# The first batch's q and k split, stored and stacked ahead of the other batches' projections

## The diff under test

Only the first two chunks (the first batch) go through the old full split on ACT and DVE. Their k is stored by SP, their q by POOL, and unit 0's stacks are issued right behind. Chunks 2 and 3 are projected ahead of unit 0's items; chunks 4 to 7 are projected between those items (after items 7, 9, 11 and 13), in banks 0 to 3, with DVE's remainders after the maxima 8, 10, 12 and 14. For chunks 2 to 7 the last remainder moves from DVE to POOL, which also issues all their stores, and ACT takes v out for all chunks in DVE's place. The scratch `rest` is doubled, the weights and the first tokens are loaded ahead of the masks, and two of the four clears of sq and sk move from POOL to DVE and are written as f32.

```diff
-        rest = view([P, 2, 512])
+        rest = [view([P, 2, 512]) for p in range(2)]
...
+        NCH = 2 * B
+        ONE = 16 * PARTS
+        AMONG = {2 * n + 1: n for n in range(4, NCH)}
+
+        def proj_bank(n, i):
+
+            return banks[:, 3 * n + i if n < 2 else (3 * (n - 2) + i) % 4, :]
+
+        def proj_before(n, i):
+
+            m = 3 * (n - 2) + i - 4
+            return divmod(m + 4, 3) if m < 0 else (m // 3 + 2, m % 3)
...
-            for dst, src in ((wqkv[:, :], a["w_qkv"]), (ident[:, :], a["ident"]), (pe_[:, 0, 0:P], a["mask_qk"]),
-                             (pe_[:, 1, 0:P], a["mask_kq"])):
+            e.dma_start(wqkv[:, :], a["w_qkv"]).then_inc(s_wq, 16)
+
+            def tokens(n):
+                e.dma_start(xT[:, n, :], a["xT"][:, n * 512:(n + 1) * 512]).then_inc(s_xT[n], 16)
+            for n in range(2):
+                tokens(n)
+            for dst, src in ((ident[:, :], a["ident"]), (pe_[:, 0, 0:P], a["mask_qk"]), (pe_[:, 1, 0:P], a["mask_kq"])):
                 e.dma_start(dst, src).then_inc(s_w, 16)
-
-            for n in range(2 * B):
-                e.dma_start(xT[:, n, :], a["xT"][:, n * 512:(n + 1) * 512]).then_inc(s_xT[n], 16)
-
-            def store(b, p):
-                e.wait_ge(s_q2, 2 * (2 * b + p) + 2)
-                e.wait_ge(s_q3, 2 * (2 * b + p) + 2)
-                for w, dst in ((0, q_dst), (1, k_dst)):
-                    if w == 0 and b:
-                        continue
-                    for r in range(PARTS):
-                        e.dma_start(dst[b, r, :, :, p * 512:(p + 1) * 512],
-                                    qk3[p][w][:, r, :]).then_inc(s_sc[p], 16)
+            for n in range(2, NCH):
+                tokens(n)
+
+            def store_k(n):
+                e.wait_ge(s_q2, 2 * n + 2)
+                e.wait_ge(s_q3, 2 * n + 2)
+                for r in range(PARTS):
+                    e.dma_start(k_dst[0, r, :, :, n * 512:(n + 1) * 512], qk3[n][1][:, r, :]).then_inc(s_sk[n], 16)
...
-            for b in range(B):
-                for p in range(2):
-                    store(b, p)
-                if b == 1:
-                    e.wait_ge(s_init, 9)
-                    for p in range(2):
-                        e.wait_ge(s_sc[p], 16 * 6)
-                if b in (1, 2):
-                    stacks(0, 0, b - 1)
+            for n in range(2):
+                store_k(n)
+            e.wait_ge(s_init, 9)
+            for half in range(2):
+                e.wait_ge(s_sc[half], ONE)
+                e.wait_ge(s_sk[half], ONE)
+                stacks(0, 0, half)
...
-            e.wait_ge(s_w, 16 * 4)
-
-            def chunk(b, p, first):
-
-                e.wait_ge(s_xT[2 * b + p], 16)
-                if not first:
-                    n = 2 * b + p - 1
-                    e.wait_ge(s_r1, 2 * n)
-                    e.wait_ge(s_v, n)
+            e.wait_ge(s_wq, 16)
+
+            def bank_free(n, i):
+                if n >= 2:
+                    n_, i_ = proj_before(n, i)
+                    if i_ < 2:
+                        e.wait_ge(s_r1, 2 * n_ + i_ + 1)
+                    else:
+                        e.wait_ge(s_v, n_ + 1)
+
+            def chunk(n):
+                e.wait_ge(s_xT[n], 16)
                 for w in range(2):
-                    nc.tensor.matmul(banks[:, 4 * p + w, :], wqkv[:, w * C:(w + 1) * C], xT[:, 2 * b + p, :],
+                    bank_free(n, w)
+                    nc.tensor.matmul(proj_bank(n, w), wqkv[:, w * C:(w + 1) * C], xT[:, n, :],
                                      start=True, stop=True).then_inc(s_proj, 1)
+                bank_free(n, 2)
                 for t in range(4):
-                    mm_ = nc.tensor.matmul(banks[:, 4 * p + 2, t * P:(t + 1) * P], xT[:, 2 * b + p, t * P:(t + 1) * P],
+                    mm_ = nc.tensor.matmul(proj_bank(n, 2)[:, t * P:(t + 1) * P], xT[:, n, t * P:(t + 1) * P],
                                            wqkv[:, 2 * C:3 * C], start=True, stop=True)
                 mm_.then_inc(s_proj, 1)
-            for p in range(2):
-                chunk(0, p, True)
-            for b in range(1, B):
-                for p in range(2):
-                    chunk(b, p, False)
-            e.wait_ge(s_r1, 4 * B)
-            e.wait_ge(s_v, 2 * B)
+            for n in range(4):
+                chunk(n)
+            e.wait_ge(s_r1, 4)
+            e.wait_ge(s_v, 2)
...
+                if k + 2 in AMONG:
+                    chunk(AMONG[k + 2])
             turn_max(0)
+            e.wait_ge(s_r1, 2 * NCH)
+            e.wait_ge(s_v, NCH)
...
-            def chunk(b, p, first):
-                n = 2 * b + p
+            def take_v(n):
+                b, p = divmod(n, 2)
+                e.wait_ge(s_proj, 3 * n + 3)
+                nc.scalar.copy(
+                    vnat[:, 4 * b:4 * b + 4, 4 * p:4 * p + 4, :].rearrange("p j t c -> p t j c"),
+                    proj_bank(n, 2).rearrange("p (t j c) -> p t j c", t=4, j=4)).then_inc(s_v, 1)
+
+            def chunk(n):
                 for w in range(2):
                     e.wait_ge(s_proj, 3 * n + w + 1)
-                    if not first:
-                        e.wait_ge(s_sc[p], 16 * PARTS * (b + 1))
-                        if w == 0 and not (isinstance(b, int) and b == 1):
-                            e.wait_ge(s_sq[p], 16 * PARTS * (b - 1))
-                    nc.scalar.copy(qk3[p][w][:, 0, :], banks[:, 4 * p + w, :]).then_inc(s_q1, 1)
+                    if n >= 2:
+                        e.wait_ge(s_sc[n % 2], ONE * (n - n % 2 - 1))
+                        e.wait_ge(s_sk[n % 2], ONE)
+                    nc.scalar.copy(qk3[n % 2][w][:, 0, :], proj_bank(n, w)).then_inc(s_q1, 1)
+                if n >= 2:
+                    take_v(n)
                 for w in range(2):
                     e.wait_ge(s_r1, 2 * n + w + 1)
-                    nc.scalar.copy(qk3[p][w][:, 1, :], rest[:, w, :]).then_inc(s_q2, 1)
-            for p in range(2):
-                chunk(0, p, True)
-            for p in range(2):
-                chunk(1, p, False)
-            with_loop(e, 2, B, lambda b: [chunk(b, p, False) for p in range(2)])
+                    nc.scalar.copy(qk3[n % 2][w][:, 1, :], rest[n % 2][:, w, :]).then_inc(s_q2, 1)
+                if n < 2:
+                    take_v(n)
+            for n in range(NCH):
+                chunk(n)
...
+            for x in (sq[0], sk[0]):
+                nc.vector.memset(x.rearrange("p h t -> p (h t)").bitcast(F32), 0.0).then_inc(s_init, 1)
+            e.wait_ge(s_w, 16 * 3)
...
-            def chunk(b, p, first):
-                n = 2 * b + p
+            def remainder(n):
                 for w in range(2):
                     e.wait_ge(s_q1, 2 * n + w + 1)
-                    if not (first and p == 0):
-                        e.wait_ge(s_q3, 2 * n + w - 1)
-                        e.wait_ge(s_q2, 2 * n + w - 1)
-                    nc.vector.tensor_tensor(rest[:, w, :], banks[:, 4 * p + w, :], qk3[p][w][:, 0, :], ALU.subtract)\
-                        .then_inc(s_r1, 1)
-                e.wait_ge(s_proj, 3 * n + 3)
-                nc.vector.tensor_copy(
-                    vnat[:, bass.ds(4 * b, 4), 4 * p:4 * p + 4, :].rearrange("p j t c -> p t j c"),
-                    banks[:, 4 * p + 2, :].rearrange("p (t j c) -> p t j c", t=4, j=4)).then_inc(s_v, 1)
+                    if n >= 2:
+                        e.wait_ge(s_q2, 2 * (n - 2) + w + 1)
+                        if n < 4:
+                            e.wait_ge(s_q3, 2 * (n - 2) + w + 1)
+                        else:
+                            e.wait_ge(s_q4, 2 * (n - 4) + w + 1)
+                    nc.vector.tensor_tensor(rest[n % 2][:, w, :], proj_bank(n, w), qk3[n % 2][w][:, 0, :],
+                                            ALU.subtract).then_inc(s_r1, 1)
+
+            for n in range(2):
+                remainder(n)
...
+            for n in range(2, 4):
+                remainder(n)
...
+                if k + 1 in AMONG:
+                    remainder(AMONG[k + 1])
...
-                nc.gpsimd.memset(sq[p], 0.0).then_inc(s_init, 1)
-                nc.gpsimd.memset(sk[p], 0.0).then_inc(s_init, 1)
                 nc.gpsimd.memset(va[p], 1.0).then_inc(s_init, 1)
+            for x in (sq[1], sk[1]):
+                nc.gpsimd.memset(x.rearrange("p h t -> p (h t)").bitcast(F32), 0.0).then_inc(s_init, 1)
...
-            for n in range(2, 2 * B):
-                b, p = divmod(n, 2)
-                e.wait_ge(s_q2, 2 * n + 1)
-                e.wait_ge(s_q3, 2 * n + 1)
-                for r in range(PARTS):
-                    e.dma_start(q_dst[b, r, :, :, p * 512:(p + 1) * 512], qk3[p][0][:, r, :]).then_inc(s_sq[p], 16)
-            e.wait_ge(s_v, 2 * B)
...
+            def store(n, w, dst):
+                b, p = divmod(n, 2)
+                for r in range(PARTS):
```

(46 more changed lines are left out.)

## The computation

```python
qkv = x @ w_qkv                                   # x: 4 x 1024 x 128
q, k, v = split(qkv); 16 heads of width 8
scores = einsum('bhqd,bhkd->bhqk', q, k) / sqrt(8)
weights = softmax(where(causal, scores, -inf))
out = einsum('bhqk,bhkd->bhqd', weights, v)
x = layernorm(x + out @ w_out)
...
```

## Baseline

| | |
|---|---|
| median of 3 runs | 1420.18 us (1419.89 to 1421.44) |
| the profiled execution: its time, its span | 1420.47 us, 1418.7 us |
| busy over the span | PE 88%, DVE 68%, ACT 46%, POOL 33% |
| busy from 40 to 50 us | PE 6.68, DVE 9.00, ACT 2.29, POOL 3.89 us |
| busy from 50 to 60 us | PE 8.44, DVE 8.97, ACT 0, POOL 0 us |
| stores of q issued by POOL, issue to landing | median 3.0 us |
| POOL's clear of 128 x 1024 f32; of 128 x 4096 bf16 | 1.02 us; 3.5 us |
| projections of one chunk on PE (six groups of matmuls), first chunk; third chunk | 6.31 to 10.78 us; 13.23 to 16.00 us |

### One profiled run, no edit

One profiled execution on the slowest core, in us unless ns is written; L12 is line 12 of the kernel. 1 busy time (PEld: TensorE's weight loads), 2 busy tenths in 40 slices (PEclk: granted clock), 3 DMA queues, 4 the chain that ended last, 5 costly groups with the idle time before them and its releaser, 6 DMA issues. The chain is left out here.

```text
span 1418.7 us, 45417 instructions
## 1 busy us (share of the span) xinstructions
PE 1246.8 (88%) x16752; PEld 764.3 (54%) x16753; DVE 959.8 (68%) x2010; ACT 657.1 (46%) x1313; POOL 470.6 (33%) x492
## 2 busy tenths in 40 slices
PE   6679999999999978999999999999999947399980
PEld 3235444444444433457465656566564626399980
DVE  6867888788877842275867667585858474466656
ACT  4146676666766664342425252433324221155553
POOL 7102211212112211042534334261615253254456
PEclk9589999999999998999999999999999978599995
DMA  6462211121121213030303030221303050322215
GB/s 193 123 203 59 52 46 53 54 61 48 48 61 52 57 33 104 28 75 24 102 22 102 0 109 15 68 56 39 91 8 90 14 150 9 107 69 63 67 55 178
DMA packets 96159, 98.87 MB, mean 70 GB/s; under 512 B 16032, under 2 KB 80416, under 8 KB 95904
## 3 DMA queue, kind: packets, MB, share of 16 engines
q1 hardware_dynamic: 82240, 81.21, 20.7%
q0 software_dynamic: 5216, 11.35, 2.5%
q10 hardware_dynamic: 8576, 4.46, 1.1%
HBM read 51.94 MB, written 24.72 MB: 54 GB/s over the span
## 5 line engine op out<-in xcount | busy, mean ns | idle before, releaser
L1451 DVE TENSOR_REDUCE arena<-banks 128x4 f32<-128x512 f32 (+3 forms) x336 | 343.6, 1067 | 82.1 <-PE banks L1231 77.3
L1388 ACT ACTIVATE arena<-banks 128x512 f32<-128x512 f32 x576 | 304.8, 605 | 184.9 <-PE banks L1231 179.9
L1231 PE MATMUL banks<-arena 99*32 99x512 bf16 (+7 forms) x6144 | 343.4, 335 | 29.0 <-ACT arena L1388 11.3
L1231 PEld LDWEIGHTS banks<-arena 96*32 96x32 bf16 (+1 forms) x6144 | 151.6, 97 | 195.9 <-ACT arena L1388 69.9
L433 PE MATMUL banks<-arena,h 128*128 128x512 f32 x512 | 226.7, 593 | 2.4 <-DVEq L378 1.0
L1573 POOL TENSOR_SCALAR_AFFINE_SELECT arena<-arena 128x512 f32<-128x512 f32 x128 | 79.6, 634 | 402.1 <-ACT arena L1388 401.3
L1298 PE MATMUL banks<-arena 128*32 128x512 f32 (+3 forms) x1536 | 153.3, 489 | 11.1 <-POOL arena L1573 10.9
L433 PEld LDWEIGHTS banks<-arena,h 128*128 128x128 f32 x512 | 94.8, 190 | 109.9 <-issue 104.4
L581 ACT ACTIVATE arena<-banks,sh 128x512 f32<-128x512 f32 x64 | 44.0, 687 | 217.9 <-PE banks L433 217.9
L449 POOL TENSOR_TENSOR arena<-arena 128x4 f32<-128x4 f32 x23 | 23.4, 1017 | 267.8 <-DVE arena L447 267.8
L962 ACT ACTIVATE arena<-banks,b_in 128x128 f32<-128x128 f32 x288 | 82.0, 368 | 62.4 <-PE banks L944 62.4
(11 more groups left out here) (171 smaller groups left out, 1768.9 us busy)
## 6 DMA issues: line engine op xcount, KB each, us to landing
arena<-arena SPq DMA_DIRECT2D x160, 128.0 KB, 2.7
arena<-k_parts SPq DMA_DIRECT2D x96, 96.0 KB
arena<-rows SPq DMA_DIRECT2D x72, 65.0 KB
arena<-q_parts SPq DMA_DIRECT2D x64, 64.0 KB
arena<-best SPq DMA_DIRECT2D x16, 256.0 KB, 4.5
k_parts<-arena SPq DMA_DIRECT2D x24, 128.0 KB, 3.1
arena<-q_parts SPq DMA_DIRECT2D x32, 96.0 KB
q_parts<-arena POOLq DMA_DIRECT2D x18, 128.0 KB, 3.0
```

The lines of the kernel that those rows point to most:

```text
L1231: ins = nc.tensor.matmul(dst[c:c + 32, :], lhs[:, c:c + 32], rhs, start=start, stop=stop, skip_group_check=True)
L1388: nc.scalar.activation(pe_[:, s % NSLOT, :], score[s % NBANK], ACT.Exp, scale=SCALE0)\
L1451: nc.vector.tensor_reduce(mx[:, 1 if k0 else 0, qt, hs[0]:hs[-1] + 1], src, AX.X, ALU.max)\
```

## Measured

About level: a run takes 0.24% less time than it did.

The changed kernel takes 1416.88 us (median of 20 runs, 1410.52 to 1419.0), the kernel before 1419.33 us beside it (20 runs, 1416.84 to 1423.34). The ratio is 0.9976, with an interval of 0.9965 to 0.9987: some 3.4 us are gained (2.45 us by the medians). The profiled execution of the changed kernel took 1414.95 us, its span is 1413.2 us.

A forecast was written before the change was run, and what follows sets the result against it. The start of unit 0's `chain` was taken to bound the kernel: items from about 25 us, lasting 31 us, with POOL's limit meeting there, move it 11.7 us sooner to about 56.5, giving 1408.5 us, between 1402 and 1415.

The forecast's parts named there:

- The path: Behind unit 0's items all follows at a fixed distance: `chain` moves from 68.25 to about 56.5 us, the end equally.
- The start of the items: Ahead of unit 0's items: POOL's clears, q stores and eight stack transfers land near 25 us; item 0 starts about 18 us sooner.
- The length of the items: Unit 0's items to `chain`: old stretch 25.4 us plus eight DVE remainders, 5.5 us, gives 31 us, to about 56.
- The second limit: POOL, 5.9 us a chunk from about 21 us: chunk 5's stores delay chunk 7's remainders, then six maxima, to about 56.5.
- The named way to no gain: Clock stays near half among unit 0's items: PE ends them near 69 us, time 1421 us; chance within 0.2%: 0.06.

## Review

### Why the prediction was wrong

The forecast was 1408.5 us, 11.7 us less than before; the measured gain is 3.4 us (ratio 0.9976). Its steps one by one:

- **The path.** It held that the start of unit 0's `chain` moves the end of the kernel by as much. On the medians this fits: `chain` moved by 2.2 us in the profiles and the time by 2.45 us. In single executions it holds only to some 5 us: from `chain` to the end of the span the eight profiles have 1344.9 to 1350.5 us, and the two profiled executions of before and changed differ by 5.5 us, 3.3 of them behind `chain`.
- **The start of the items.** The first item was forecast for about 25 us; it started at 25.34 instead of 42.80. Right for this execution: 17.5 us are won there. That was in part luck, as in four of the seven profiles of the new order VectorE's first maximum came 2 to 3 us later (last section), which the forecast did not foresee.
- **The length of the items.** This step failed. It took the old stretch of 25.4 us, added only VectorE's eight remainders, 5.5 us, and so took the projections themselves to be free. From VectorE's first maximum to the chain the stretch went from 24.3 to 39.5 us; VectorE's busy time grew by 4.5 us of that, about as forecast, and its idle time from 1.95 to 12.7 us, of which 8.0 are waits for an item that stands behind a projected chunk.
- **The second limit.** POOL was forecast to work without a break from 21 us and to hold chunk 7's remainders to 49.5 us. But chunk 4 is projected only behind item 7, so POOL stood idle for 9.47 us, and the remainders of chunk 7 ended at 59.03. The forecast priced POOL's work rightly (6.1 us a chunk for 5.9) and forgot to ask when it is fed.
- **The named way to no gain.** It was the clock: at half speed TensorE would be full with items and projections, and the time 1421 us. The clock was at 0.50 from 20 us until near the end of chunk 4's projection, and then rose. So the mechanism was there for a part of the stretch, and its weight in the forecast's sum, none, was too low.

The main cause of the measured outcome is that TensorE's four projections among the items are exposed: 17.5 us are won ahead of the items, and 15.2 lost in them. Of these 15.2, VectorE's added work is 4.5, which was forecast; its waits behind projected chunks are 8.0, its waits for ScalarE's casts 3.3, and its other gaps shrank by 0.5. VectorE has at most one item in hand (two pairs of banks), TensorE works in the order of its program, and so each projected chunk keeps the next item back. At half clock the projection of chunk 4 took 5.1 us and kept VectorE waiting for 4.4; at full clock the other three kept it waiting for 0.9 to 1.5.

This was tried. With the projections of chunks 4 to 7 cut short on TensorE (32 of 512 columns of q and k, one of the four tiles of v), and every other engine's work kept, the stretch fell from 39.5 to 32.8 us and the time to 0.9923 of the kernel before (in that run the clock was also at full for the early items, and at half for the late ones). Between two kernels that both had four sets of buffers for the parts instead of two, the same cut made the stretch 2.6 us shorter although its mean granted clock was lower, 0.52 for 0.80. With eight matmuls of no use that kept the clock at full from 20 to 56 us, and whole projections, the stretch fell to 34.8 although work was added, and the wait at chunk 4 from 4.4 to 1.9 us.

The Trainium skill says of this clock ("TensorE: Matmul & The Clock Gate", What's actually happening) that a gate passes half or all of its pulses according to how busy the engine has been. On the two levels these traces agree: read in steps of 2 us, the granted clock of the changed kernel is 0.50 or 1.00 from 20 to 86 us but for the two steps in which it changes, and the extra matmuls in TensorE's idle gaps kept it at 1.00. On how busy the engine was the rows are less plain: from 28 to 32 us of the changed kernel TensorE was busy with items for 3.92 of 4 us, and the clock stayed at 0.50.

The second cause lies behind the first: the cast of a chunk reuses the buffer of the chunk two before it and waits until that one's stores have landed. With four sets of buffers instead of two the stretch fell by 4.4 us, to 35.2. It does not set the end by itself: with chunks 4 and 5 projected earlier POOL got chunk 4 some 8 us sooner and the stretch stayed at 39.4 us, because three chunks then ran in large part at half clock (3.5 to 3.9 us of waiting each, 12.0 in all four). The extra matmuls and the four sets together gave 32.4 us. The forecast stretch, counted from the first maximum, was 29.8 us (31 less the 1.2 from the first item to its maximum). Of the 9.7 us over it, 7 are thus shown by runs. The rest was not taken apart: with both remedies VectorE still waited 5.5 us behind the four projected chunks, at full clock, and with short projections and four sets TensorE waited for a free bank and its items ran at half clock.

### What to carry to other kernels

Work that is "placed among" other work on an in-order engine is free only if its consumer has enough in hand to live on meanwhile: set the length of the inserted piece, at the clock that this stretch really has, against what the double buffer holds. When work is moved behind a later event, follow the engine that is fed by it: its busy time may be right and its start wrong, and every buffer that it must free comes late by that idle time.

### What was not expected of the hardware

VectorE's three small casts at the start (the identity and two masks), 0.22 to 0.25 us each when nothing stands in the way, can take 3.6 us and move the start of the items by 2 to 3 us. POOL's clear of ones begins at 6.26 us and takes two spans of about 3.5 us. In the changed kernel's profile the first cast began at 6.16, just ahead of it:

```profile
6.16 0.23 DVE L1443 CAST identb<-ident 128x128 bf16<-128x128 f32 x1 [0.95 <-DMA arena<-in_mask_kq]
6.30 3.62 DVE L1443 CAST mask_qk<-arena 128x128 bf16<-128x128 f32 x1
6.43 3.55 DVE L1443 CAST mask_kq<-arena 128x128 bf16<-128x128 f32 x1
9.90 1.27 DVE L1454 TENSOR_TENSOR arena<-banks,arena 128x512 f32<-128x512 f32 x2
```

In the run with chunks 4 and 5 earlier, whose edit comes only later in the program, the masks landed 1 us later, and the casts stood behind both clears:

```profile
7.16 2.69 DVE L1443 CAST identb<-ident 128x128 bf16<-128x128 f32 x1 [1.96 <-DMA arena<-in_mask_kq]
7.30 2.62 DVE L1443 CAST mask_qk<-arena 128x128 bf16<-128x128 f32 x1
9.84 3.61 DVE L1443 CAST mask_kq<-arena 128x128 bf16<-128x128 f32 x1
9.97 3.48 DVE L1454 TENSOR_TENSOR arena<-banks,arena 128x512 f32<-128x512 f32 x2
```

The seven profiles with the changed order split the same way: with the first cast at 6.04 to 6.17 us the first maximum came at 25.7 to 26.5, with it at 6.28 to 7.16 at 28.1 to 29.6 (the two latest, 29.3 and 29.6, also had the extra matmuls ahead of the items). The Trainium skill ("SBUF — State Buffer", SBUF: two separate sides) says that VectorE in some of its modes and POOL share a pair of ports that one of them holds for a whole instruction while the other stands. These lines agree, since the casts end as POOL's clears end (9.83 and 13.43 us in the changed kernel's profile). No run took the clears away, so that the ports are the reason is the reading of traces, not an experiment.
